# A fused feed-forward, Mamba and feed-forward kernel: the late rows' additions and fetches are put elsewhere in Mamba's first steps

## The chip, the cores and the metric

One core of one Trainium2 chip runs the whole program. The metric is the device time in microseconds, the median of three runs. TensorE (PE) multiplies matrices, VectorE (DVE) and ScalarE (ACT) do elementwise work, GpSimd (POOL) does small elementwise work and issues the indexed DMAs, SyncE (SP) issues the plain ones.

## What is computed

The input is 8 sequences of 1024 tokens of 128 numbers: 64 tiles of 128 tokens. Three blocks follow each other, all in float32:

```python
x = x + 0.5 * ffn(layernorm(x))      # 8 experts, the best 2 of each token
x = x + mamba(layernorm(x))          # Mamba with an MLP behind it
x = x + 0.5 * ffn(layernorm(x))      # the same experts
```

In `ffn` each token's two experts (128 to 512, ReLU, 512 to 128, with biases) are weighted by a softmax over their two scores. In `mamba` a projection gives z, x, B, C and dt; x, B and C go through a causal convolution of 4 taps and SiLU; then comes the state-space recurrence in chunks (a masked product within a chunk, a state that is carried between chunks), the output is gated by SiLU(z), normalised and projected; a gated MLP follows.

## The kernel before

**The experts** are run on sorted rows. The 64 tiles are dealt into three groups for each feed-forward; a group's rows are scattered to the DRAM tensor `xs` by indexed DMAs from GpSimd (`pos` holds the places), TensorE works through pairs of sorted tiles, the results go to `ys`, and GpSimd fetches two rows for each token (`fetch`, line 466: two indexed DMAs of 128 x 128 numbers for a tile). VectorE adds them to X with their weights (`add_rows`: lines 1653 and 1658, and for the first feed-forward the statistics in line 1469).

**Mamba** follows as a pipeline of steps, k = -1 to 18, each over a block of 4 tiles (QT = 4; chunks i = 0 to 3). Step k does chunk work of block k, prepares block k + 1 (projection, convolution, decays) and finishes blocks k - 1 to k - 3 (output projection, MLP). Each engine's order within a step is written out by hand in its own `step` function; engines meet at semaphores alone, and each engine's queue is worked off in order.

**The late rows.** The last group of the first feed-forward (c = 2, 24 tiles, in six groups of GTILES = 4) is added only in Mamba's steps 0 to 5: `gather_last(2, k)` on GpSimd issues the 8 fetches of one group in step k, `add_last(2, k)` on VectorE waits for all 8 and adds them at the end of the same step. The rows lie in a ring of two groups (RING = 2), so the fetches of group q wait for the additions of group q - 2. X's rows that are added here are those of the last blocks, which Mamba reads much later.

What the names of the steps are on each engine:

- GpSimd, from a step's start: `decay(k, 3)` (line 557, the rate products of chunk 3), `newton` (lines 545 to 548, twelve small instructions that wait for VectorE's `seed`, line 1868), `norm_h` (564), the fetches (466), `softplus_a` (513 to 517, waits for all four gate values of block k + 1, ScalarE's line 798), `residual` (570), `softplus_b` (522 to 537, waits for VectorE's reciprocal, line 1791), `decay(k + 1, 0)` to `decay(k + 1, 2)` (557). `decay(i)` has two buffers: for i = 2 it waits until TensorE has used the product of i = 0 (line 1224).
- VectorE, at a step's end: convolution (1779, 1781), `add_last`, `gated(k - 2, 1)` (line 1903: block 1 of the MLP's gated product, from a PSUM bank), then at the next step's start `norm_both` and `norm_one` (1754), `state` and `output` of chunk 3 (1842 to 1857), `gated(., 2)` (1903), `seed` (1864 to 1868). Earlier in a step: `join` (1894, waits for TensorE's output projection, 1287), `steps_r` (1790, 1791, waits for ScalarE's exponential of the softplus).
- ScalarE: `gate(k - 2, 3)` (line 848) waits for `gated(k - 2, 1)`; behind it come `copy_g` and `exp_r` (813), for which TensorE's decay products wait.
- TensorE, at a step's end: decay products (1224) between output projections (1287); the up products of the MLP (1312), of which the third waits for `gated(k - 2, 1)` and the fourth, the first work of the next step, for `gated(k - 2, 2)`.

Of the kernel before, what the change touches and what calls it, by code (L numbers as in the profile page):

```python
# [27 lines left out]
GROUPS = 3  # L28
# [6 lines left out]
GTILES = 4  # L35
RING = 2
# [4 lines left out]
SIZE = tuple(n for s in SIZES for n in s)  # L41
# [63 lines left out]
def wait(eng, sem, value):  # L105

    if isinstance(value, int) and value <= 0:
        return
    eng.wait_ge(sem, value)


def bc(ap, n):

    return ap.unsqueeze(2).to_broadcast([ap.shape[0], ap.shape[1], n])


def rep(ap, n):

    return ap.unsqueeze(1).to_broadcast([ap.shape[0], n, ap.shape[1]])


def macaron(nc, x, cst, small, wmam, w1p, w2p, b2p, out):
    ctx = ExitStack()
    with ctx:
# [194 lines left out]
        def last_rows(c, t):  # L319

            return GR[:, t % (RING * GTILES)] if c < GROUPS else GB[0][:, t]

        FIRST = 0
# [113 lines left out]
        def _(pool):  # L437
# [3 lines left out]
            def scatter(c, t0, t1):  # L441

                g = c % GROUPS
                if t0 == 0:
                    pool.wait_ge(placed, c + 1)
                    if g == 2:
                        pool.wait_ge(rider_xn, RIDE0[c // GROUPS + 1])
                    else:
                        pool.wait_ge(xn_ready, QUAD0[c + 1])
                    if c in STORE:  # L450
                        pool.wait_ge(s_zero[STORE.index(c)], DMAS)
                for t in range(t0, t1):
                    for w in range(2):
                        pool.indirect_dma_start(  # L454
                            out=xs[c], out_offset=bass.IndirectOffsetOnAxis(ap=pos[g][:, w, t:t + 1], axis=0),
                            in_=xn_tile(c, t), in_offset=None).then_inc(scattered[c], DMAS)

            def stored(c):

                for u in range(TR):  # L460
                    pool.wait_ge(slots_out[u], DMAS * PAIR0[c + 1] // TR)

            def fetch(c, t, rows, landed):

                for w in range(2):
                    pool.indirect_dma_start(  # L466
                        out=rows[:, w, :], out_offset=None, in_=ys[c],
                        in_offset=bass.IndirectOffsetOnAxis(ap=pos[c % GROUPS][:, w, t:t + 1], axis=0)
                    ).then_inc(landed, DMAS)
# [15 lines left out]
                for t in range(SIZE[c]):  # L485
                    fetch(c, t, GB[1][:, t], gathered_mid[t // GTILES])

            def gather_last(c, q):

                if q == 0:  # L490
                    stored(c)

                    pool.wait_ge(combined, BEGIN[c] + TILES * (c // GROUPS))
                    pool.wait_ge(scattered[c], DMAS * 2 * SIZE[c])
                if c < GROUPS and q >= RING:

                    pool.wait_ge(combined, BEGIN[c] + GTILES * (q - RING + 1))
                for t in range(GTILES * q, GTILES * (q + 1)):
                    fetch(c, t, last_rows(c, t), gathered_last[q])

            def hold(sem, value):


                if isinstance(value, int) and value <= 0:
                    return
                pool.wait_ge(sem, value)
                pool.sem_inc(pool_tick, 1)
# [33 lines left out]
            def newton(n):  # L541

                hold(m_seed, n)
                for it in range(3):
                    own.link(pool.tensor_tensor(NW, NY, NY, ALU.mult))
                    own.link(pool.tensor_tensor(NW, NW, NV, ALU.mult))
                    own.link(pool.tensor_scalar(NW, NW, -0.5, 1.5, ALU.mult, ALU.add))
                    last = pool.tensor_tensor(NY, NY, NW, ALU.mult)
                    if it < 2:
                        own.link(last)  # L550
                last.then_inc(m_nw, 1)

            def decay(k, u, i):

                hold(m_da, k + 1)
                hold(m_r, QT * k + i - 1)
                pool.tensor_tensor(SLH[i % 2], rep(TRI, HEADS), bc(DA[u][:, 4 * i:4 * i + 4], P), ALU.mult  # L557
                                   ).then_inc(m_sl, 1)

            def norm_h(k, u):  # L560
                hold(m_nw, k + 2)
                hold(m_h, k + 1)
                hold(m_hT, k)
                pool.tensor_tensor(HN, HH[u], bc(NY[:, QT:2 * QT], P), ALU.mult).then_inc(m_hn, 1)
# [25 lines left out]
            def step(k, u, ahead, now, roots, back2):  # L590
                v = 1 - u
                if now:
                    decay(k, u, 3)
                if k == QUADS - 2:
                    scatter(3, 0, 1)
                if roots and k < QUADS:
                    newton(k)
                if back2 and k < QUADS:
                    norm_h(k - 2, u)
                if 0 <= k - FIRST < SIZE[2] // GTILES:  # L600
                    gather_last(2, k - FIRST)
                if k == LATE:
                    ln_root(1, BEGIN[2], SIZE[2], 2)
                if k == ROUTE_AT - 1:
                    ln_root(2, BEGIN[3], SIZE[3], 1)
                if k == QUADS - 2:
                    scatter(3, 1, 4)
                if ahead:
                    softplus_a(k + 1, v)
                if back2:  # L610
                    residual(k - 2, u)
                if k == QUADS - 1:
                    scatter(3, 4, 6)
                    ln_root(3, BEGIN[4], SIZE[4], 1)
                if k >= QUADS - 1:
                    scatter(3, *SCATTERED_IN[k])
                if ahead:
                    softplus_b(k + 1, v)
                    decay(k + 1, v, 0)
                    decay(k + 1, v, 1)  # L620
                    decay(k + 1, v, 2)

            for f in range(2):
                c = GROUPS * f
                if f == 0:
                    scatter(c, 0, SIZE[c])
                scatter(c + 1, 0, SIZE[c + 1])
                gather_first(c)
                scatter(c + 2, 0, SIZE[c + 2])
                gather_mid(c + 1)  # L630
                if f == 1:
                    for q in range(SIZE[c + 2] // GTILES):
                        gather_last(c + 2, q)
                if f == 0:
                    pool.wait_ge(m_set, 1)
                    pool.wait_ge(rows_ready, PAIR0[GROUPS])
                    for i in range(4):
                        own.mark(pool.memset(CO[0][:, i:i + 1], 2.0 / (4 * i + 3)))
                        own.mark(pool.memset(CO[1][:, i:i + 1], 2.0 / (4 * i + 1)))
                    for k in range(-1, QUADS + 2):  # L640
                        step(k, k % 2, k < QUADS - 1, 0 <= k < QUADS, k >= 1, k >= 2)
# [820 lines left out]
        def _(dve):  # L1462
# [305 lines left out]
            def conv(k, u, b):  # L1768

                c = b  # L1770
                dve.wait_ge(m_xr, NX * k + b + 1)
                wait(dve, m_xc, QT * (k - 1) + b + 1)
                w = sm("convw")[:, 4 * b:4 * b + 4]
                if b == 0:
                    link(dve.tensor_scalar(CV[:, c, :], XR[u][:, b, 3:515], w[:, 3:4], None, ALU.mult))
                else:
                    dve.wait_ge(m_tap, (NX - 1) * k + b)
                for t in (0, 1):
                    link(dve.scalar_tensor_tensor(CV[:, c, :], XR[u][:, b, t:t + 512], w[:, t:t + 1],  # L1779
                                                  CV[:, c, :], ALU.mult, ALU.add))  # L1780
                dve.scalar_tensor_tensor(CV[:, c, :], XR[u][:, b, 2:514], w[:, 2:3],
                                         CV[:, c, :], ALU.mult, ALU.add).then_inc(m_cvd, 1)
# [115 lines left out]
            def gated(k, b):  # L1898
                if b == 0:
                    wait(dve, m_dn, k)  # L1900
                dve.wait_ge(m_sg, QT * k + b + 1)
                dve.wait_ge(m_up, QT * k + b + 1)
                dve.tensor_tensor(AT[:, b, :], psB[:, :], SG[b % 2], ALU.mult).then_inc(m_at, 1)  # L1903
# [20 lines left out]
            def step(k, u, ahead, now, back1, back2, back3):  # L1924
# [109 lines left out]
                    weigh_w(k, u, 3)  # L2034
                if ahead:
                    conv(n, v, 2)
                if 0 <= k - FIRST < SIZE[2] // GTILES:
                    add_last(2, k - FIRST)
                if k == -1:
                    norms(BEGIN[1], SIZE[1])  # L2040
                if back2:
                    gated(k - 2, 1)
                if k == QUADS + 1:
                    keep_logits(4, 0, SIZE[4] // GTILES)
                    chain(4, 0)
# [90 lines left out]
```

## Time and profile before

| | us |
|---|---|
| median of 3 runs | 1466.19 |
| lowest, highest | 1464.62, 1471.73 |
| the profiled execution | 1464.5 |
| its span in the trace | 1462.6 |
| its mean granted TensorE clock | 0.963 of full speed |

The span runs from the first to the last instruction in the trace; 1.9 us of the profiled execution lie around it. Mamba takes the middle of the span, from about 388 us to about 1099; its step 3 is the stretch from 534 to 575.

### The profile page before, as it was taken

What the parts mean: (1) busy time and instruction counts of PE and PEld (TensorE: products, weight loads), DVE (VectorE), ACT (ScalarE), POOL (GpSimd) and SP (SyncE); (2) the same over time, 40 slices, a digit from 0 to 9 for tenths busy, and PEclk for the clock granted to TensorE, in tenths of its full rate; (3) what the DMA queues carried; (4) which work ended last, traced back from release to release, by engine and by line L of the source; (5) the groups of instructions that cost most, each with busy time, mean ns of one, the idle gap of its engine ahead of it and who ended that gap; (6) DMA issues with size and microseconds to landing.
All of it is one profiled execution on the core that took longest, in us unless ns stands there. A gap on an engine that the chain in (4) does not pass through costs nothing. (4 is left out here: it accounts for less than half of the span.)

```text
span 1462.6 us, 32205 instructions
## 1 busy us (share of the span) xinstructions
PE 1273.3 (87%) x8731; PEld 1071.5 (73%) x8732; DVE 983.1 (67%) x3023; ACT 842.1 (58%) x2122; POOL 759.6 (52%) x1111
## 2 busy tenths in 40 slices
PE   4399999999777899999999999989888999998950
PEld 4399999999544566656667777666658999998950
DVE  7744554777476788898888788887737555455642
ACT  4256666666454555665667766566355666665620
POOL 1775657373154655555453333445760743774755
PEclk9999999999888899999999999999999999999985
DMA  9933334343000000000000000001011333442452
GB/s 344 381 104 102 107 108 118 90 121 99 19 15 15 15 10 9 13 15 2 1 2 1 1 2 1 1 5 69 33 55 48 110 102 93 123 121 84 124 155 70
DMA packets 120247, 105.66 MB, mean 72 GB/s; under 512 B 13616, under 2 KB 107824, under 8 KB 119600
## 3 DMA queue, kind: packets, MB, share of 16 engines
q1 hardware_dynamic: 103728, 70.49, 15.8%
q0 software_dynamic: 16384, 33.59, 7.8%
q8 instruction: 59, 0.97, 0.3%
q14 instruction: 76, 0.62, 0.1%
HBM read 49.50 MB, written 54.53 MB: 71 GB/s over the span
## 5 line engine op out<-in xcount | busy, mean ns | idle before, releaser
L466 POOL DMA_INDIRECT arena<-ys,pos x256 | 245.3, 958 | 178.0 <-DMA ys<-arena 101.8
L454 POOL DMA_INDIRECT xs<-arena,pos x256 | 247.4, 966 | 159.9 <-DVE pos L1576 83.7
L1082 PE MATMUL bank<-arena 128*128 128x128 f32 x2432 | 298.4, 276 | 2.1 <-ACT arena L696 2.1
L1107 PE MATMUL bank<-W,arena 128*128 x2432 | 297.6, 276 | 1.6 <-DVE arena L1625 1.6
L1082 PEld LDWEIGHTS bank<-arena 128*128 128x128 f32 x2432 | 285.3, 193 | 3.2 <-ACT arena L696 3.2
L1107 PEld LDWEIGHTS bank<-W,arena 128*128 128x128 f32 x2432 | 284.7, 193 | 1.9 <-issue 1.8
L1625 DVE TENSOR_SCALAR arena<-bank,arena 128x128 f32<-128x128 f32 x608 | 171.1, 344 | 150.4 <-PE bank L1082 106.5
L705 ACT ACTIVATE arena<-W 128x516 f32 x304 | 177.2, 641 | 64.7 <-ACT arena L711 35.3
L711 ACT ACTIVATE arena<-bank,arena 128x128 f32<-128x128 f32 x608 | 173.1, 375 | 2.5 <-PE bank L1082 2.5
L696 ACT ACTIVATE arena<-bank 128x256 f32<-128x256 f32 (+1 forms) x152 | 62.7, 412 | 172.7 <-PE bank L1066 138.3
L1645 DVE TENSOR_TENSOR arena<-bank,B 128x128 f32<-128x128 f32 x304 | 73.9, 284 | 73.1 <-PE bank L1107 68.8
L557 POOL TENSOR_TENSOR arena<-CST,arena 128x512 f32<-128x512 f32 x64 | 76.9, 1212 | 81.3 <-PE bank L1224 76.8
L1224 PE MATMUL bank<-arena,CST 128*128 128x512 f32 x128 | 68.5, 623 | 17.3 <-POOL arena L557 7.7
L1066 PE MATMUL bank<-CST,arena 128*128 128x128 f32 x304 | 59.7, 278 | 26.9 <-DMA arena<-xs 21.7
L1779 DVE SCALAR_TENSOR_TENSOR arena<-arena,SMALL 128x512 f32<-128x512 f32 x96 | 78.9, 822 | 2.5 <-ACT arena L790 0.2
L1256 PEld LDWEIGHTS bank<-arena 128*128 128x128 f32 x512 | 67.2, 199 | 13.8 <-issue 8.7
L1256 PE MATMUL bank<-arena 128*128 128x64 f32 x512 | 67.8, 277 | 9.9 <-DVE arena L1826 6.9
L1308 PE MATMUL bank<-arena,WMAM 128*128 128x512 f32 x128 | 68.7, 618 | 8.2 <-ACT arena L848 8.1
L848 ACT ACTIVATE arena<-bank 128x512 f32<-128x512 f32 x64 | 38.2, 597 | 62.6 <-PE bank L1308 51.7
L807 ACT ACTIVATE arena<-bank 128x512 f32<-128x512 f32 x64 | 38.3, 599 | 58.9 <-PE bank L1236 58.3
L1903 DVE TENSOR_TENSOR arena<-bank,arena 128x512 f32<-128x512 f32 x64 | 44.0, 688 | 39.3 <-PE bank L1312 37.7
L1312 PE MATMUL bank<-arena,WMAM 128*128 128x512 f32 x128 | 66.3, 599 | 3.9 <-DVE arena L1903 3.9
(272 smaller groups left out, 2345.4 us busy)
## 6 DMA issues: line engine op xcount, KB each, us to landing
arena<-xs SPq DMA_DIRECT2D x152, 128.0 KB
ys<-arena SPq DMA_DIRECT2D x152, 128.0 KB
xs<-arena SPq DMA_DIRECT2D x2, 3584.0 KB, 38.9
W<-w2p SPq DMA_DIRECT2D x2, 2048.0 KB, 12.1
xs<-arena SPq DMA_DIRECT2D x1, 4096.0 KB, 28.7
xs<-arena,pos POOLq DMA_INDIRECT x256, 2.2
arena<-ys,pos POOLq DMA_INDIRECT x256, 2.5
out<-X SPq DMA_DIRECT2D x6, 512.0 KB, 6.3
```

The lines of the kernel that those rows point to most:

```text
L454: pool.indirect_dma_start(out=xs[c], out_offset=bass.IndirectOffsetOnAxis(ap=pos[g][:, w, t:t + 1], axis=0), in_=xn_tile(c, t), in_offset= ...
L466: pool.indirect_dma_start(out=rows[:, w, :], out_offset=None, in_=ys[c], in_offset=bass.IndirectOffsetOnAxis(ap=pos[c % GROUPS][:, w, t:t ...
L557: pool.tensor_tensor(SLH[i % 2], rep(TRI, HEADS), bc(DA[u][:, 4 * i:4 * i + 4], P), ALU.mult).then_inc(m_sl, 1)
L705: act.activation(w1c[2 * r + a], W1[:, ds(e[a], 1), :], ACT.Copy).then_inc(w1_ready, 1)
L711: last = act.activation(Hh[par][:, h, 0:P], psHid[par][0][:, h * P:(h + 1) * P], ACT.Relu, bias=w1c[2 * r][:, HID + h:HID + h + 1])
L1082: last = pe.matmul(psHid[par][a][:, h * P:(h + 1) * P], w1c[2 * r + a][:, h * P:(h + 1) * P], xT[par][:, a * P:(a + 1) * P], start=True, s ...
L1107: last = pe.matmul(psOut[par][:, a * P:(a + 1) * P], Hh[par][:, h, a * P:(a + 1) * P], W2[:, ds(e[a], 1), h, :], start=(h == 0), stop=(h = ...
L1256: last = pe.matmul(psY[:, h * HD:(h + 1) * HD], MT[i % 2][:, h, :], XD[i % 2][:, h * HD:(h + 1) * HD], start=False, stop=(h == HEADS - 1))
L1308: pe.matmul(psA[:, :], wm("gate")[:, b * P:(b + 1) * P], HT, start=True, stop=True).then_inc(m_ga, 1)
L1625: last = dve.tensor_scalar(Hh[par][:, h, P:2 * P], psHid[par][1][:, h * P:(h + 1) * P], w1c[2 * r + 1][:, HID + h:HID + h + 1], 0.0, ALU.a ...
L1645: last = dve.tensor_tensor(Yb[r][:, a:a + 1, :], psOut[r % 2][:, a * P:(a + 1) * P].unsqueeze(1), B2[:, ds(e[a], 1), :], ALU.add)
L1779: link(dve.scalar_tensor_tensor(CV[:, c, :], XR[u][:, b, t:t + 512], w[:, t:t + 1], CV[:, c, :], ALU.mult, ALU.add))
```

## The change

On VectorE the additions of the late rows change places with the gated product of block 1. On GpSimd the eight fetches of a group are no longer issued in one run: two (tile 0) come ahead of the Newton iteration, four (tiles 1 and 2) stay where all eight were, and two (tile 3) are put between decays 1 and 2 of the next block. The second feed-forward's use of `gather_last` is as before.

```diff
-            def gather_last(c, q):
+            def gather_last(c, q, i0, i1):
 
-                if q == 0:
+                if q == 0 and i0 == 0:
                     stored(c)
...
-                if c < GROUPS and q >= RING:
+                if c < GROUPS and q >= RING and i0 == 0:
 
                     pool.wait_ge(combined, BEGIN[c] + GTILES * (q - RING + 1))
-                for t in range(GTILES * q, GTILES * (q + 1)):
+                for t in range(GTILES * q + i0, GTILES * q + i1):
                     fetch(c, t, last_rows(c, t), gathered_last[q])
...
                 if now:
                     decay(k, u, 3)
+                if 0 <= k - FIRST < SIZE[2] // GTILES:
+                    gather_last(2, k - FIRST, 0, 1)
...
                 if 0 <= k - FIRST < SIZE[2] // GTILES:
-                    gather_last(2, k - FIRST)
+                    gather_last(2, k - FIRST, 1, 3)
...
                     decay(k + 1, v, 0)
                     decay(k + 1, v, 1)
+                if 0 <= k - FIRST < SIZE[2] // GTILES:
+                    gather_last(2, k - FIRST, 3, GTILES)
+                if ahead:
                     decay(k + 1, v, 2)
...
                 if ahead:
                     conv(n, v, 2)
+                if back2:
+                    gated(k - 2, 1)
                 if 0 <= k - FIRST < SIZE[2] // GTILES:
                     add_last(2, k - FIRST)
                 if k == -1:
                     norms(BEGIN[1], SIZE[1])
-                if back2:
-                    gated(k - 2, 1)
```

The lines of VectorE, ScalarE and TensorE are numbered 5 higher in the changed kernel.

VectorE at the end of step 2, before. Line 1903 is the gated product, 1653, 1658 and 1469 are the additions and their statistics, 1754 the normalisations of the next step:

```order
L1779 SCALAR_TENSOR_TENSOR arena<-arena,SMALL 128x512 x2
L1781 SCALAR_TENSOR_TENSOR arena<-arena,SMALL 128x512
L1653 SCALAR_TENSOR_TENSOR X<-arena,wtop,X 128x128 x4
L1658 SCALAR_TENSOR_TENSOR X<-arena,wtop,X 128x128 x4
L1469 BN_STATS st<-X 128x6 x4
L1903 TENSOR_TENSOR arena<-bank,arena 128x512
L1754 TENSOR_SCALAR arena<-X,mean,rs 128x128 x8
```

And now, with the same operations five lines further down:

```order
L1784 SCALAR_TENSOR_TENSOR arena<-arena,SMALL 128x512 x2
L1786 SCALAR_TENSOR_TENSOR arena<-arena,SMALL 128x512
L1908 TENSOR_TENSOR arena<-bank,arena 128x512
L1658 SCALAR_TENSOR_TENSOR X<-arena,wtop,X 128x128 x4
L1663 SCALAR_TENSOR_TENSOR X<-arena,wtop,X 128x128 x4
L1474 BN_STATS st<-X 128x6 x4
L1759 TENSOR_SCALAR arena<-X,mean,rs 128x128 x8
```

The gated product has moved ahead of the additions; the normalisations stay behind both.

GpSimd around a step's end, before: the four decays (line 557), of which the last opens the next step, and the Newton iteration behind them:

```order
L536 TENSOR_TENSOR arena<-arena 128x16
L537 TENSOR_TENSOR arena<-arena,ANEG 128x16
L557 TENSOR_TENSOR arena<-CST,arena 128x512 x4
L545 TENSOR_TENSOR arena<-arena 128x8
L546 TENSOR_TENSOR arena<-arena 128x8
```

And now (these lines of GpSimd's kept their numbers):

```order
L536 TENSOR_TENSOR arena<-arena 128x16
L537 TENSOR_TENSOR arena<-arena,ANEG 128x16
L557 TENSOR_TENSOR arena<-CST,arena 128x512 x2
L466 DMA arena<-ys,pos 128x128 x2
L557 TENSOR_TENSOR arena<-CST,arena 128x512 x2
L466 DMA arena<-ys,pos 128x128 x2
L545 TENSOR_TENSOR arena<-arena 128x8
```

The first pair of fetches is the end of the step's group, the second pair the beginning of the next step's. Between the Newton iteration and the softplus, before and now, 8 fetches have become 4:

```order
L564 TENSOR_TENSOR arena<-arena 128x512
L466 DMA arena<-ys,pos 128x128 x8
L513 TENSOR_TENSOR arena<-arena,SMALL 128x16
L515 TENSOR_SCALAR arena<-arena 128x16
L516 TENSOR_SCALAR arena<-arena 128x16
```

```order
L564 TENSOR_TENSOR arena<-arena 128x512
L466 DMA arena<-ys,pos 128x128 x4
L513 TENSOR_TENSOR arena<-arena,SMALL 128x16
L515 TENSOR_SCALAR arena<-arena 128x16
L516 TENSOR_SCALAR arena<-arena 128x16
```

Nothing else has moved on these two engines; the orders of TensorE, ScalarE and SyncE are as they were.

## Rows read from the trace of the kernel before

**Rows 1.** The page: the span and the busy shares.
```profile
span 1462.6 us, 32205 instructions
...
PE 1273.3 (87%) x8731; PEld 1071.5 (73%) x8732; DVE 983.1 (67%) x3023; ACT 842.1 (58%) x2122; POOL 759.6 (52%) x1111
```

**Rows 2.** Timeline of GpSimd in step 3: start, duration, engine, line, operation.
```profile
540.60 1.04 POOL L466 DMA_INDIRECT arena<-ys,pos  x1
...
549.87 0.94 POOL L466 DMA_INDIRECT arena<-ys,pos  x1 [0.30 <-issue]
...
550.83 0.23 POOL L513 TENSOR_TENSOR arena<-arena,SMALL 128x16 f32<-128x16 f32 x1
...
552.68 1.27 POOL L570 TENSOR_TENSOR arena<-X,arena 128x512 f32<-128x512 f32 x1
...
561.29 3.01 POOL L557 TENSOR_TENSOR arena<-CST,arena 128x512 f32<-128x512 f32 x2 [0.27 <-POOL arena L537]
...
568.26 1.04 POOL L557 TENSOR_TENSOR arena<-CST,arena 128x512 f32<-128x512 f32 x1 [3.96 <-PE bank L1224]
```

**Rows 3.** Timeline of VectorE in step 3.
```profile
550.06 1.12 DVE L1894 SCALAR_TENSOR_TENSOR arena<-bank,arena 128x128 f32<-128x128 f32 x4 [0.29 <-issue]
...
553.00 0.98 DVE L1790 TENSOR_SCALAR arena<-arena 128x16 f32<-128x16 f32 x1 [0.36 <-ACT arena L833]
...
564.77 1.12 DVE L1653 SCALAR_TENSOR_TENSOR X<-arena,wtop,X 128x128 f32<-128x128 f32 x4
...
568.01 0.69 DVE L1903 TENSOR_TENSOR arena<-bank,arena 128x512 f32<-128x512 f32 x1
...
568.62 3.34 DVE L1754 TENSOR_SCALAR arena<-X,mean,rs 128x128 f32<-128x128 f32 x8
...
573.92 0.68 DVE L1903 TENSOR_TENSOR arena<-bank,arena 128x512 f32<-128x512 f32 x1
```

**Rows 4.** Timelines of ScalarE and TensorE in step 3.
```profile
549.63 0.38 ACT L798 ACTIVATE arena<-bank 128x256 f32<-128x256 f32 x1
...
568.80 0.60 ACT L848 ACTIVATE arena<-bank 128x512 f32<-128x512 f32 x1 [2.62 <-DVE arena L1903]
...
571.72 1.10 PE L1224 MATMUL bank<-arena,CST 128*128 128x512 f32 x2 [1.49 <-ACT arena L813]
...
573.10 1.02 PE L1224 MATMUL bank<-arena,CST 128*128 128x512 f32 x2
...
574.65 1.13 PE L1312 MATMUL bank<-arena,WMAM 128*128 128x512 f32 x2 [0.53 <-DVE arena L1903]
```

**Rows 5.** Timeline at the kernel's end: last fetch, and what waits for it.
```profile
1452.22 0.94 POOL L466 DMA_INDIRECT arena<-ys,pos  x1 [0.30 <-issue]
...
1454.68 1.14 DVE L1653 SCALAR_TENSOR_TENSOR X<-arena,wtop,X 128x128 f32<-128x128 f32 x4 [7.58 <-DMA arena<-ys,pos]
```

**Rows 6.** Timelines of steps 6 and 7, which fetch nothing.
```profile
691.09 2.14 DVE L1754 TENSOR_SCALAR arena<-X,mean,rs 128x128 f32<-128x128 f32 x8
...
714.36 0.38 ACT L798 ACTIVATE arena<-bank 128x256 f32<-128x256 f32 x1
...
715.01 0.22 POOL L513 TENSOR_TENSOR arena<-arena,SMALL 128x16 f32<-128x16 f32 x1 [9.83 <-ACT arena L798]
```

**Rows 7.** Timelines of GpSimd and VectorE in step 0.
```profile
437.46 2.78 POOL L557 TENSOR_TENSOR arena<-CST,arena 128x512 f32<-128x512 f32 x2 [0.27 <-POOL arena L537]
...
439.27 1.91 DVE L1653 SCALAR_TENSOR_TENSOR X<-arena,wtop,X 128x128 f32<-128x128 f32 x4
...
443.30 2.87 DVE L1754 TENSOR_SCALAR arena<-X,mean,rs 128x128 f32<-128x128 f32 x8
```

**Rows 8.** Two windows in step 13: busy time by engine, TensorE's granted clock.
```profile
core 0: us, PE busy (x) PEld busy (x) DVE busy (x) ACT busy (x) POOL busy (x), PEclk, DMA share, GB/s
959.00:962.00 3.00, 0.00 (x0) 0.00 (x0) 2.96 (x10) 0.86 (x2) 0.36 (x1) 1.00 0.00 0
...
963.00:966.00 3.00, 3.00 (x15) 2.91 (x14) 2.09 (x3) 2.15 (x3) 2.20 (x6) 0.50 0.03 8
```

More of the change, by code:

```diff
@@ L632, in _ @@
                     for q in range(SIZE[c + 2] // GTILES):
-                        gather_last(c + 2, q)
+                        gather_last(c + 2, q, 0, GTILES)
                 if f == 0:
```

## The prediction, made before the changed kernel ran

> **What bounds the kernel now.** Read the page first: TensorE is busy for 87% of 1462.6 us and VectorE for 67% [rows 1], but these are means over stages with different limits, and the change touches only steps 0 to 5 of Mamba. So I go to the timelines of one such step, 3, engine by engine; steps 2, 4 and 5 repeat its order and, but for the start of the softplus, its times within a few tenths.
>
> What the reader should see is a loop. VectorE waits for TensorE's last output projection at 550.06 (0.29 us of idle), then for ScalarE's exponential at 553.00 (0.36 us) [rows 3], and from there works without a stop to the gated product of block 2 of the step before, which starts at 573.92 and ends at 574.60. TensorE is through with the decay products at 574.12 and waits 0.53 us for that product before it may overwrite the bank (574.65) [rows 4]. From there on it works on, to the projection that VectorE's 550.06 waits for in the next step. So **in the second half of a fetching step VectorE is the limit**: all that pushes its 573.92 back pushes the whole loop back. GpSimd has one short piece in the loop: its eight fetches run from 540.60 to 550.81 and the softplus starts right behind them, at 550.83 [rows 2], though the last gate value it needs was ready at 550.01 [rows 4].
>
> **The change on VectorE.** The gated product of block 1 is moved ahead of the addition of the late rows. Before: additions from 564.77, product 568.01 to 568.70, normalisations from 568.62 [rows 3]. ScalarE's last gate waits 2.62 us for that product (568.80), and TensorE's decay product 2 waits 1.49 us for what ScalarE does behind it (571.72) [rows 4]. After, the product ends near 565.4 and both waits go. But nothing is gained by that alone: VectorE has the same work in another order, the normalisations still start at 568.6, and TensorE merely waits longer at its 574.65. I cost this half at nothing; its cover is VectorE's own busy stretch.
>
> **The change on GpSimd, front.** Only four fetches stand ahead of the softplus instead of eight, so it may start when the gate values are there. In step 7, which fetches nothing, it starts 0.27 us after the last of them ends (714.74 to 715.01) [rows 6]. For step 3 that gives 550.28, 0.55 us earlier. The residual addition behind it (552.68 to 553.95) ends earlier too; VectorE's 553.00 instruction, which takes 0.98 us and ends as this one does, is held by it [rows 2, 3]. VectorE is free 0.36 us before 553.00 and would be let through by the residual 0.6 us earlier. **Gain: 0.6 us in each of steps 2 to 5.** In steps 0 and 1 VectorE is not waiting there: none. The first pair of fetches is put ahead of the Newton iteration, where GpSimd waits for VectorE anyway: nothing.
>
> **The change on GpSimd, back.** The last pair of fetches now stands between decays 1 and 2. GpSimd idles 3.96 us there, waiting for TensorE [rows 2], so the pair, some 2.5 us, costs GpSimd nothing in steps 2 to 5. But it must also land. Before, the last fetch started at 549.87 and its rows were added at 564.77, with over 12 us to spare [rows 2, 3]. Now the earlier decays end at 564.30, the second of the pair starts about 1.5 us behind (two starts of a run are 1.3 us apart: 540.60 to 549.87 in seven), at 565.8. How long from its start to the data? At the kernel's end VectorE waits for just this: fetch at 1452.22, addition at 1454.68, so 2.46 us [rows 5]. The rows are there at 568.3. VectorE, with the product done at 565.4, **stands still for 2.9 us**, since the addition waits for all eight fetches of its group and everything else (normalisations, state, output, product 2) is queued behind it.
>
> The Trainium skill, DMA: Bandwidth & Descriptors, section "Anatomy of one DMA", gives a fixed cost of about 2.0 us, most of it completion, plus the bytes at 436 GB/s. For 64 KB that is an estimate of 2.15 us; by it the stall would be 0.3 us shorter in each of six steps and the sum 1.9 us smaller.
>
> **Contention.** VectorE and GpSimd slow each other. The eight normalisations take 3.34 us beside two decays of 1.04 us and 2.14 us alone [rows 2, 3, 6]: 1.2 us lost. Now the additions stand there. Four of them took 1.91 us instead of 1.12 in step 0, where a decay pair ran on for 0.97 us beside them (until 440.24) [rows 3, 7]: 0.8 lost in 1. Beside two decays that would be 1.7, so between 0 and 0.5 us more than now is lost; the additions being the nearer row, but their last part being statistics of one operand, I take 0.3. Steps 2 to 5: 2.9 + 0.3 - 0.6 = 2.6 us each, **10.4 us**.
>
> **Steps 0 and 1** have no gated product to fill time. In step 0 the decays end at 440.24, the data comes 4.0 us later, at 444.2, and VectorE is there at 439.27 [rows 7]: 4.9 us of stall. The contention of before (0.79 us on the additions, 2.87 - 2.14 = 0.73 on the normalisations) shrinks to about 0.8 us, as the decays run mostly in the stall; so 4.9 - 0.7 = 4.2 us. The pair pushes decay 2 back by some 0.7 us here, which this stall covers. Step 1 repeats step 0's rows 42.8 us later. **8.4 us.**
>
> **TensorE's clock.** Before product 2 TensorE now has nothing to do for some 5 us: it is through at about 572 and is let go near 577. In step 13 it stood still from 959 to 962, and in 963 to 966, fully busy, it had 0.50 of its clock, 1.2 GHz instead of 2.4 [rows 8]. Three microseconds of work at half rate cost 1.5 us. The new gap is longer than that one, and what follows it is dense work on the loop, so I take 1.5 us for each of the gaps that end steps 2 to 5: **6.0 us**, bounds 0 and 12 (if the low clock lasts twice as long each time). The gaps of steps 0 and 1 I cost at nothing more: between 0 and 1.5 us each.
>
> The Trainium skill, TensorE: Matmul & The Clock Gate, Part 1, says that the throttled state is the default and activity releases it; by it the gaps cost what stands above, without it the sum ends at 18.8 us.
>
> **Sum:** 8.4 + 10.4 + 6.0 = 24.8 us. On the profiled execution, 1464.5 us (span 1462.6 and 1.9 around it), that is 1489.3; it lay 1.7 below the median, so the forecast is **1491.0 us**.
>
> **Rivals.**
> A, stall without the clock: TensorE keeps 2.4 GHz through the gaps, as it does through today's short ones. 1466.2 + 18.8 = 1485.0.
> B, half of it: the stall is partly taken up in the next step, if the loop has slack that I don't see (the waits of 0.29 and 0.36 us say it has little) [rows 3]. About 1474.
> C, not slower: the rows land before VectorE reaches them. It decides at 1.1 us between the decays' end (564.30) and the addition, against the 4.0 I have; that would need a fetch that lands in well under a microsecond, or decays that end 3 us earlier. Then only the front counts: 4 x 0.6 = 2.4, 1463.8.
> D, faster: as C, and VectorE is not the limit behind the product, so that the 1.49 us of TensorE's wait in rows 4 come back in four steps too: 4 x (1.5 + 0.6) = 8.4, 1457.8. Against it: in rows 3 none of VectorE's rows from 564.77 to 573.92 has idle time ahead of it.
> That the change doesn't move what it says is excluded by the order of instructions shown above.
>
> **Chances.** Forecast 0.50, A 0.28, B 0.07, C 0.09, D 0.06. What a measurement of this kernel tells from no change is 0.5%, 7.3 us: forecast, A and B are slower (0.85), C is the same (0.09), D faster (0.06). The range leaves out C and D: from 1473 (B) to 1499 (each low clock twice as long in part, or the gaps of steps 0 and 1 costing as well).
>
> **What would show it.** Right: in steps 0 to 5 VectorE's additions (now lines 1658 and 1663) show idle time ended by a fetch, 4.9 us in two and 2.9 us in four; the softplus starts 0.3 us behind the last gate value; TensorE has a gap of about 5 us before line 1317's product, and a granted clock of 0.5 right behind it; steps 3 to 5 take about 4 us longer each, those from 7 on as long as before. Wrong: no such idle, steps no longer than now; or additions that wait while product 2 is not later, which would mean that the second half had slack.

## The result: 1506.6 us, 2.5% slower

The median of four runs is **1506.63 us** (1499.19 to 1510.67), beside 1466.53 for the kernel before (four runs, 1464.62 to 1471.73). The ratio is 1.0248, with a 95% interval of 1.0213 to 1.0282. The forecast was 1491.0 with a range up to 1499: the side was right, the loss is 40 us instead of 25.

The page of the profiled execution (1505.43 us; its mean granted clock is 0.939, before 0.963) has the busy times of before within 2 us on VectorE, ScalarE and GpSimd; TensorE's matmuls took 22 us more for the same 8731 of them [rows 1]:

```profile
span 1503.5 us, 32209 instructions
...
PE 1295.1 (86%) x8731; PEld 1089.4 (72%) x8732; DVE 984.3 (65%) x3023; ACT 842.5 (56%) x2122; POOL 757.9 (50%) x1111
```

The end of step 3 on VectorE (start, duration, engine, line, operation, and in brackets the idle time ahead), to be read beside [rows 3]:

```profile
582.07 0.68 DVE L1908 TENSOR_TENSOR arena<-bank,arena 128x512 f32<-128x512 f32 x1
585.79 2.58 DVE L1658 SCALAR_TENSOR_TENSOR X<-arena,wtop,X 128x128 f32<-128x128 f32 x4 [3.05 <-DMA arena<-ys,pos]
588.41 1.14 DVE L1663 SCALAR_TENSOR_TENSOR X<-arena,wtop,X 128x128 f32<-128x128 f32 x4
...
590.49 2.14 DVE L1759 TENSOR_SCALAR arena<-X,mean,rs 128x128 f32<-128x128 f32 x8
...
594.59 0.68 DVE L1908 TENSOR_TENSOR arena<-bank,arena 128x512 f32<-128x512 f32 x1
```

The same stretch on GpSimd: softplus, decays 0 and 1, the last pair of fetches, decays 2 and 3 [rows 2].

```profile
567.71 0.22 POOL L513 TENSOR_TENSOR arena<-arena,SMALL 128x16 f32<-128x16 f32 x1 [8.42 <-ACT arena L803]
...
578.59 3.01 POOL L557 TENSOR_TENSOR arena<-CST,arena 128x512 f32<-128x512 f32 x2 [0.27 <-POOL arena L537]
581.75 1.30 POOL L466 DMA_INDIRECT arena<-ys,pos  x1 [0.15 <-issue]
583.35 0.96 POOL L466 DMA_INDIRECT arena<-ys,pos  x1 [0.31 <-issue]
585.55 1.04 POOL L557 TENSOR_TENSOR arena<-CST,arena 128x512 f32<-128x512 f32 x1 [1.24 <-PE bank L1229]
586.85 1.05 POOL L557 TENSOR_TENSOR arena<-CST,arena 128x512 f32<-128x512 f32 x1 [0.26 <-PE bank L1229]
```

The fetch starts at 583.35 and lets VectorE go at 585.79, 2.44 us later; VectorE was free at 582.75 and stood still for 3.05 us.

TensorE there: the last decay product, then nothing, then product 2 [rows 4].

```profile
588.67 1.02 PE L1229 MATMUL bank<-arena,CST 128*128 128x512 f32 x2
595.33 2.08 PE L1317 MATMUL bank<-arena,WMAM 128*128 128x512 f32 x2 [5.63 <-DVE arena L1908]
...
600.71 4.38 PE L1323 MATMUL bank<-WMAM,arena 128*128 128x128 f32 x32
```

Busy time by engine in windows of that stretch, with TensorE's granted clock (PEclk):

```profile
core 0: us, PE busy (x) PEld busy (x) DVE busy (x) ACT busy (x) POOL busy (x), PEclk, DMA share, GB/s
...
590.00:594.00 4.00, 0.00 (x0) 0.00 (x0) 3.90 (x15) 0.00 (x0) 0.38 (x1) 0.73 0.06 16
594.00:598.00 4.00, 2.67 (x7) 1.64 (x8) 2.39 (x8) 1.48 (x4) 1.00 (x5) 0.50 0.00 0
598.00:602.00 4.00, 4.00 (x21) 4.00 (x21) 0.75 (x4) 1.04 (x4) 2.39 (x8) 0.50 0.01 4
602.00:606.00 4.00, 4.00 (x38) 4.00 (x37) 2.48 (x7) 0.67 (x2) 3.05 (x4) 0.99 0.12 33
```

Product 2 takes 2.08 us where it took 1.13 [rows 4]. From 594 to 602 TensorE is busy for 6.67 us at half its clock, 1.2 GHz instead of 2.4: 3.3 us lost, where the forecast had 1.5.

In step 0 the stall is 5.01 us, and TensorE's clock falls in a stretch where it fell before as well, for longer. VectorE's additions in the kernel after:

```profile
445.24 1.40 DVE L1658 SCALAR_TENSOR_TENSOR X<-arena,wtop,X 128x128 f32<-128x128 f32 x4 [5.01 <-DMA arena<-ys,pos]
```

The windows behind them, after:

```profile
448.00:456.00 8.00, 4.01 (x17) 3.54 (x17) 5.76 (x23) 1.59 (x5) 0.93 (x5) 0.74 0.03 8
456.00:464.00 8.00, 5.99 (x19) 4.59 (x19) 3.38 (x9) 3.46 (x7) 5.29 (x12) 0.50 0.06 16
464.00:472.00 8.00, 7.14 (x11) 3.70 (x12) 2.01 (x6) 2.41 (x9) 1.49 (x5) 0.50 0.06 16
```

and of the kernel before:

```profile
452.00:460.00 8.00, 5.65 (x19) 3.67 (x18) 2.73 (x7) 3.29 (x9) 5.24 (x10) 0.65 0.08 22
460.00:468.00 8.00, 7.47 (x29) 4.82 (x30) 4.34 (x9) 3.87 (x10) 5.83 (x9) 0.71 0.17 46
```

**Where the 40.9 us are.** The last instruction of `seed` (line 1868, now 1873) marks each step. The table gives the time from one mark to the next. The column "forecast" puts the prediction's terms where they fall: a gap that ends a step costs in the next one. "Filled", "next step" and "earlier" are experiments below.

| stretch | before | after | difference | forecast | filled | next step | earlier |
|---|---|---|---|---|---|---|---|
| start to mark 1 | 449.38 | 454.13 | +4.75 | +4.2 | 456.13 | 448.07 | 455.98 |
| step 1 | 42.80 | 48.97 | +6.17 | +4.2 | 44.55 | 41.81 | 46.04 |
| step 2 | 41.71 | 45.00 | +3.29 | +2.6 | 43.39 | 39.27 | 43.74 |
| step 3 | 41.30 | 47.76 | +6.46 | +4.1 | 44.53 | 39.93 | 45.48 |
| step 4 | 41.06 | 47.35 | +6.29 | +4.1 | 44.10 | 39.51 | 46.21 |
| step 5 | 41.40 | 46.24 | +4.84 | +4.1 | 44.43 | 39.88 | 45.63 |
| step 6 | 40.97 | 41.85 | +0.88 | +1.5 | 39.29 | 40.70 | 40.94 |
| mark 7 to the end | 764.0 | 772.2 | +8.2 | 0 | 765.9 | 763.7 | 765.4 |

So 7.9 us of the profile's miss of 16.1 (40.9 instead of 24.8) lie ahead of mark 7 and 8.2 behind it, where nothing was changed. Not all of the first row comes from Mamba either. At Mamba's start, near 381 us and ahead of all that was changed, the kernel after is already 0.8 us behind the kernel before and "filled" 2.9 us; the change itself gives 3.9 us in that row. A difference of 1 or 2 us there between two columns says nothing.

### The profile page after: what moved, and what is told of

It is laid out like the page before. It is cut to its first block and busy times, and to the rows that moved or that the text cites. A ratio compares the mean times of both kernels' runs of the same rounds, so it can differ in the third digit from the quotient of the medians.

```text
span 1503.5 us, 32209 instructions
## 1 busy us (share of the span) xinstructions
PE 1295.1 (86%) x8731; PEld 1089.4 (72%) x8732; DVE 984.3 (65%) x3023; ACT 842.5 (56%) x2122; POOL 757.9 (50%) x1111
## 5 line engine op out<-in xcount | busy, mean ns | idle before, releaser
L1317 PE MATMUL bank<-arena,WMAM 128*128 128x512 f32 x128 | 71.9, 645 | 24.6 <-DVE arena L1908 24.6
L1658 DVE SCALAR_TENSOR_TENSOR X<-arena,wtop,X 128x128 f32<-128x128 f32 x128 | 44.9, 392 | 58.5 <-DMA arena<-ys,pos 58.4
L1313 PE MATMUL bank<-arena,WMAM 128*128 128x512 f32 x128 | 71.5, 642 | 7.9 <-ACT arena L853 7.9
L812 ACT ACTIVATE arena<-bank 128x512 f32<-128x512 f32 x64 | 38.4, 599 | 70.9 <-PE bank L1241 70.5
```

Source lines behind the costliest of these rows:

```text
L1313: pe.matmul(psA[:, :], wm("gate")[:, b * P:(b + 1) * P], HT, start=True, stop=True).then_inc(m_ga, 1)
L1317: pe.matmul(psB[:, :], wm("up")[:, b * P:(b + 1) * P], HT, start=True, stop=True).then_inc(m_up, 1)
```

## Experiments

Each ratio is to the kernel before on the same chip.

**1. VectorE's half alone.** The kernel before with this:

```diff
+                if back2:
+                    gated(k - 2, 1)
                 if 0 <= k - FIRST < SIZE[2] // GTILES:
                     add_last(2, k - FIRST)
...
-                if back2:
-                    gated(k - 2, 1)
```

> VectorE's half of the change alone: the gated product of block 1 ahead of the additions, all eight fetches in one run as before. Theory (a late landing is the whole loss; VectorE has the same work in another order): within 2 us of the kernel before, 1464 to 1468, additions with no wait, ScalarE's gate no longer waiting 2.6 us for line 1903's product. Rival (the moved product itself costs, because the contention with GpSimd now falls on other instructions): 4 to 8 us slower. Rival (VectorE was not the limit): 1458.

Measured: 1470.37 us (ten runs, 1464.11 to 1477.0), ratio 1.0024 (1.0003 to 1.0045); the profiled execution 1464.1 beside the 1464.5 of before. VectorE in step 3:

```profile
564.84 0.68 DVE L1903 TENSOR_TENSOR arena<-bank,arena 128x512 f32<-128x512 f32 x1
565.44 1.12 DVE L1653 SCALAR_TENSOR_TENSOR X<-arena,wtop,X 128x128 f32<-128x128 f32 x4
...
568.68 3.35 DVE L1754 TENSOR_SCALAR arena<-X,mean,rs 128x128 f32<-128x128 f32 x8
573.99 0.68 DVE L1903 TENSOR_TENSOR arena<-bank,arena 128x512 f32<-128x512 f32 x1
```

and TensorE at product 2:

```profile
574.72 1.13 PE L1312 MATMUL bank<-arena,WMAM 128*128 128x512 f32 x2 [2.25 <-DVE arena L1903]
```

The product comes 3.2 us earlier, the normalisations where they came before, and TensorE's 1.49 + 0.53 us of waiting [rows 4] become 2.25 in one place. Steps 2 to 4 take 41.71, 41.30 and 41.08 us, as before. In the trace the half is worth nothing, as forecast. The median is 2 us above that of before on this chip (1468.29) and outside the 1464 to 1468 that were expected; four of the ten runs lie at 1475.6 to 1477.0 with a granted clock of 0.953 to 0.955, three at 1464.1 to 1466.3 with 0.962 to 0.964. A cost of the swap of up to 0.45% is not excluded.

TensorE's gap at the end of the next step, and the window behind it, for experiment 3:

```profile
615.80 1.13 PE L1312 MATMUL bank<-arena,WMAM 128*128 128x512 f32 x2 [2.26 <-DVE arena L1903]
```

```profile
616.00:620.00 4.00, 4.00 (x32) 3.52 (x32) 1.85 (x8) 1.86 (x5) 1.80 (x9) 1.00 0.00 0
```

**2. GpSimd's half alone.** The changed kernel with VectorE's old order (the diff of 1, backwards).

> GpSimd's half alone: fetches in three places, VectorE's order as before. Theory: nearly all of the loss, 1500 to 1510; the additions wait 4.9 us in steps 0 and 1 and 3.6 us in steps 2 to 5 (there is no product between), and the product's 0.7 us comes behind them, so the sum is that of the changed kernel within 3 us. Rival (the two halves do harm only together, as the product ahead uses up slack): clearly under 1490.

Measured: 1503.64 us (1502.74 to 1509.91), ratio 1.0251 (1.0223 to 1.0279): the whole loss. VectorE reaches the additions sooner and waits longer, 3.83 us in step 3 (3.75 to 4.76 in steps 2 to 5, where 3.6 were expected; 5.0 in steps 0 and 1):

```profile
586.26 2.40 DVE L1658 SCALAR_TENSOR_TENSOR X<-arena,wtop,X 128x128 f32<-128x128 f32 x4 [3.83 <-DMA arena<-ys,pos]
```

**3. Without the third place.** The changed kernel, with two fetches ahead of the Newton iteration and six behind it.

```diff
-                    gather_last(2, k - FIRST, 1, 3)
+                    gather_last(2, k - FIRST, 1, GTILES)
...
-                if 0 <= k - FIRST < SIZE[2] // GTILES:
-                    gather_last(2, k - FIRST, 3, GTILES)
```

> As the changed kernel, but the last pair of fetches stays with the middle ones: 2 ahead of the Newton iteration, 6 behind it, none between decays 1 and 2. Theory: the stall goes in all six steps and TensorE's low-clock stretches of steps 3 to 6 with it; 1462 to 1467, at best 1.5 us faster than before by the earlier softplus. Rival (the loss comes from fetches ahead of the Newton iteration, or from the moved product): 1480 or more.

Measured: 1475.18 us (ten runs, 1470.85 to 1477.93), ratio 1.0037 (1.002 to 1.0054). No addition waits for a fetch any more, so 31 us of the 40 hang on the last pair alone (1506.6 less 1475.2). Steps 2 to 4 take 41.53, 41.16 and 40.74 us, 0.1 to 0.3 less than before: that is the softplus that starts earlier, and it is less than the 0.6 forecast. VectorE there, behind the addition of TensorE's projection, which starts at 553.65:

```profile
555.82 1.36 DVE L1820 TENSOR_TENSOR arena<-arena 128x256 f32<-128x256 f32 x1
557.10 0.16 DVE L1793 TENSOR_SCALAR arena<-arena 128x16 f32<-128x16 f32 x1
```

The instruction for the softplus, which took 0.98 us beside GpSimd's residual [rows 3], takes 0.16 now; but the product ahead of it (line 1817 before, 0.42 us at 552.22) is held by the residual in its place and takes 1.36. From the addition to the end of the 128x16 instruction it is 3.61 us, before 3.92 (550.06 to 553.98): 0.3 us gained. But steps 5 and 6 take 44.29 and 42.49, where before has 41.40 and 40.97, which I had not expected. TensorE at the end of step 4 (mark 5 is at 619.39):

```profile
618.86 2.07 PE L1315 MATMUL bank<-arena,WMAM 128*128 128x512 f32 x2 [2.26 <-DVE arena L1906]
```

and the windows around it show why:

```profile
616.00:620.00 4.00, 1.74 (x4) 0.63 (x3) 3.36 (x12) 1.48 (x4) 1.22 (x3) 0.83 0.13 33
620.00:624.00 4.00, 4.00 (x18) 3.48 (x17) 0.96 (x3) 0.00 (x0) 2.03 (x11) 0.50 0.00 0
624.00:628.00 4.00, 4.00 (x32) 4.00 (x31) 1.94 (x5) 1.31 (x3) 3.18 (x4) 0.82 0.07 16
```

A gap of 2.26 us is followed by half the clock here; in experiment 1 the gap of 2.26 us at the same place (615.80) is not.

Mark 1, too, comes 3.8 us later than before (453.19 beside 449.38), though no addition waits. Ahead of the first of the additions the clock is low in a stretch in which the kernel before has all of it. Experiment 3, and the kernel before 1 us earlier:

```profile
417.00:427.00 10.00, 8.29 (x15) 4.27 (x15) 2.51 (x7) 3.89 (x12) 3.39 (x7) 0.51 0.10 26
```

```profile
416.00:426.00 10.00, 7.86 (x41) 5.39 (x40) 4.24 (x10) 6.55 (x17) 3.79 (x7) 1.00 0.10 27
```

So what this kernel keeps of the loss, 5 to 7 us by the runs on its chip, is falls of the clock by its trace. The expected 1462 to 1467 was missed; why these falls come is open.

**4. The gap filled.** The changed kernel, with decay product 3 done five times instead of once; the extra 3.6 us of matmuls a step write what the last one writes again, so the output is the same.

```diff
+                if i == 3 and 1 <= k <= 6:
+                    for _ in range(4):
+                        pe.matmul(R[:, :], LOW, SLH[i % 2].rearrange("p h l -> p (h l)"), start=True, stop=True)
                 pe.matmul(R[:, :], LOW, SLH[i % 2].rearrange("p h l -> p (h l)"), start=True, stop=True).then_inc(m_r, 1)
```

> The changed kernel with work added: in steps 0 to 5 TensorE repeats decay product 3 four times (4.1 us, same result, same bank) ahead of the one it signals, in the gap in which it waits for VectorE's product 2. The stall stays (5.0 us in two steps, 3.0 us in four). Theory (the low clock behind the gap is the part of the loss that was sized too small, 3 us a step and not 1.5): 12 to 20 us faster than the changed kernel, 1485 to 1495, granted clock 1.00 behind the gaps of steps 2 to 5. Rival (the clock is no part; the loop is longer for another reason): no faster than the changed kernel, or slower by what is added.

Measured: **1488.80 us** (1484.07 to 1490.52), ratio 1.014 (1.012 to 1.0159): 18 us less than the changed kernel (16 by the two ratios, each to before on its own chip), with more work. VectorE's stalls are still there, 23.2 us in all six steps beside 22.4 in the changed kernel. TensorE around the gap, with the repeats (1231) ahead of it:

```profile
581.42 3.60 PE L1231 MATMUL bank<-arena,CST 128*128 128x512 f32 x8
584.85 1.02 PE L1232 MATMUL bank<-arena,CST 128*128 128x512 f32 x2
588.07 1.13 PE L1320 MATMUL bank<-arena,WMAM 128*128 128x512 f32 x2 [2.19 <-DVE arena L1911]
...
590.86 3.74 PE L1326 MATMUL bank<-WMAM,arena 128*128 128x128 f32 x32
```

and the window behind it:

```profile
588.00:592.00 4.00, 3.93 (x30) 3.46 (x31) 1.85 (x9) 1.87 (x6) 1.61 (x8) 1.00 0.02 4
```

The gap is 2.19 us instead of 5.63, the clock 1.00 instead of 0.50, product 2 takes 1.13 us again. In the table, steps 1 to 6 take 16.9 us less than in the changed kernel, though the stalls are no shorter. (The profiled executions are 21.4 us apart; 6.3 of these lie behind mark 7, where the two programs are the same.) What stays in steps 3 to 5, 3.0 to 3.2 us each above before, is the stall without the clock; 2.6 was forecast.

**5. The additions in the next step.** The kernel before, with the additions of step k done in the first half of step k + 1, behind `sums`; the fetches stay in one run.

```diff
+                if 0 <= k - 1 - FIRST < SIZE[2] // GTILES:
+                    add_last(2, k - 1 - FIRST)
...
-                if 0 <= k - FIRST < SIZE[2] // GTILES:
-                    add_last(2, k - FIRST)
```

> The kernel before, with each group's additions moved from the end of step k into the first half of step k + 1, behind VectorE's copies of the sums, where it waits 1.5 us for ScalarE; fetches as before, landed since some 20 us. Theory (in a fetching step VectorE's second half is the limit, so 3.2 us less there is what the step gets shorter by, down to TensorE's own length of 38.7 us): steps 2 to 5 take 38.7 to 39.5 us instead of 41.3, 8 to 14 us faster in all, 1453 to 1460. Rival (TensorE and VectorE are in balance, or the additions delay the chunk work by as much): within 3 us of before.

Measured: **1455.87 us** (1454.83 to 1457.56), ratio 0.9917 (0.9898 to 0.9937), faster than the kernel before. VectorE at mark 4:

```profile
569.08 0.17 DVE L1868 TENSOR_SCALAR arena<-arena 128x8 int32<-128x8 int32 x1
569.78 0.69 DVE L1903 TENSOR_TENSOR arena<-bank,arena 128x512 f32<-128x512 f32 x1 [0.53 <-PE bank L1312]
...
570.75 1.12 DVE L1653 SCALAR_TENSOR_TENSOR X<-arena,wtop,X 128x128 f32<-128x128 f32 x4
571.91 1.14 DVE L1658 SCALAR_TENSOR_TENSOR X<-arena,wtop,X 128x128 f32<-128x128 f32 x4
```

The rows have long landed, and the 3.2 us of additions are no longer in the half of the step in which VectorE is the limit. Steps 2 to 5 take 39.3 to 39.9 us instead of 41.1 to 41.7; 38.7 to 39.5 were expected.

**6. The same with the fetches in three places.** As 5, with GpSimd and the product of block 1 as in the changed kernel.

> The change's three places for the fetches, with the additions moved into the next step as well, so that nothing waits for the last pair. Theory (the pair's place is harmful only because its group is added right behind it): no wait ahead of the additions, 1450 to 1460, at best 2 us faster than the same kernel with the fetches in one run. Rival (the fetches between decays cost by themselves, through GpSimd or the queue): 5 us or more slower than that one.

Measured: 1460.21 us (1458.63 to 1460.8), ratio 0.9944 (0.9926 to 0.9963). Steps 2 to 5 take 39.17, 39.99, 39.56 and 39.93 us, those of experiment 5 within 0.1. The last pair starts at the end of the step as in the changed kernel and costs nothing here: its place is harmful only to one who waits for it in the same step. The kernel is 4 us slower than experiment 5 all the same, where at best 2 us faster were expected. That is close to the rival's 5 us, but it does not lie in the steps that the rival means: 3.3 us of it are behind mark 7 (767.0 us, experiment 5 763.7), with falls of the clock that experiment 5 lacks (0.57 from 800 to 804), and 1.1 are in step 1.

**7. The pair earlier.** The changed kernel, with the last pair between decays 0 and 1.

```diff
                     decay(k + 1, v, 0)
-                    decay(k + 1, v, 1)
                 if 0 <= k - FIRST < SIZE[2] // GTILES:
                     gather_last(2, k - FIRST, 3, GTILES)
                 if ahead:
+                    decay(k + 1, v, 1)
                     decay(k + 1, v, 2)
```

> The changed kernel with the last pair one decay earlier, between decays 0 and 1. Theory (stall = landing less VectorE's arrival): the pair is issued one decay of about 1.5 us earlier, so the additions wait 3.4 us in steps 0 and 1 and 1.5 us in steps 2 to 5, 12.8 us in place of 22; 1485 to 1498, at the lower end if TensorE's shorter gap lets it keep its clock. Rival (a fetch in mid decays costs a fixed amount wherever it stands): as the changed kernel.

Measured: 1491.84 us (1485.13 to 1494.89), ratio 1.0151 (1.0116 to 1.0187). The stalls are 3.82 and 3.72 us in steps 0 and 1 and 2.38 to 2.53 in steps 2 to 5, larger than expected. VectorE in step 3:

```profile
577.96 0.68 DVE L1908 TENSOR_TENSOR arena<-bank,arena 128x512 f32<-128x512 f32 x1
581.10 1.14 DVE L1658 SCALAR_TENSOR_TENSOR X<-arena,wtop,X 128x128 f32<-128x128 f32 x4 [2.45 <-DMA arena<-ys,pos]
582.27 2.66 DVE L1663 SCALAR_TENSOR_TENSOR X<-arena,wtop,X 128x128 f32<-128x128 f32 x4
```

The last fetch starts at 578.46 and its data comes 2.64 us later, 0.2 more than in the kernel after. And VectorE arrives sooner behind the start of the decays, 3.50 us (575.14 to 578.64) instead of 4.16 (578.59 to 582.75), so that a pair which is issued one decay earlier has gained only 0.8 us on it. All six stalls together are 17.4 us, 5.0 less than the 22.4 of the kernel after, yet the kernel is 15 us faster: to mark 7 the table gives 7.3 us less and from there on 6.8 less, and what is more than the stalls fits the clock: 0.951 of full speed over the kernel instead of 0.939.

**8. Experiment 3 with a little filling.** As 3, with decay product 3 done twice.

> The variant with 2 fetches ahead of the Newton iteration and 6 behind it, and TensorE repeating decay product 3 once (1.0 us, same result) in steps 0 to 5, in its wait for VectorE's product 2. Theory (that variant's 7 us against the kernel before are low-clock stretches that come by chance of phase, not a longer loop): within 3 us of the kernel before, 1464 to 1471. Rival (the moved fetches or the moved product lengthen the loop): 1473 or more, as without the repeat.

Measured: 1471.65 us (ten runs, 1466.59 to 1474.03), ratio 1.0016 (1.0002 to 1.0031). Steps 5 and 6 take 41.11 and 39.30 us instead of 44.29 and 42.49, and the clock stayed up behind the four gaps of steps 2 to 5, now 1.4 us long. That it is the added product which keeps it up is not shown: experiment 1 kept its clock behind gaps of 2.26 us without it. The median lies just above the expected 1464 to 1471. Of the 6.4 us that these two steps gain, the medians show 3.5: in the profiled execution the stretch from mark 7 to the end takes 771.9 us, 5.2 more than in experiment 3, with the same instructions.

## Why the prediction was right and wrong

**The swap on VectorE** costs nothing: right by the trace (experiment 1); its runs leave up to 0.45% open.

**The fetches' wait**: right. 2.9 us were forecast for steps 2 to 5 and the trace has 3.05 to 3.16; 4.9 for steps 0 and 1, and it has 5.01 and 4.94. The second of the pair starts 1.75 us behind the decays' end (581.60), not 1.5, and the data comes 2.44 us behind its start, not 2.46. By the Trainium skill, DMA: Bandwidth & Descriptors, section "Anatomy of one DMA", an estimate of 2.15 us; the trace is nearer to the row of the kernel's end [rows 5].

**Contention**: right in its sum. The additions with their statistics take 4.70 us (585.79 to 590.49) instead of 3.24 (564.77 to 568.01), the normalisations 2.14 instead of 3.34 [rows 3]: 0.26 us more, 0.3 forecast.

**The front gain** was half or less of what I took: the softplus is let go by the last gate value, as forecast, but a step gains 0.1 to 0.3 us by it and not 0.6 (experiment 3). I had seen that the residual holds VectorE, but not that moving it earlier puts it beside another instruction of VectorE's, which it holds as long (0.42 to 1.36 us). This is 1.2 to 2 us over four steps. The Trainium skill, GPSIMD Engine Reference, section 8, has the two engines share their SBUF interfaces, with contention for VectorE's instructions in a 2-port performance mode or with two inputs from SBUF. The product of two operands agrees; for the 128x16 instruction with one operand, which took 0.98 us instead of 0.16, no run here shows in which mode it ran.

**The step that failed is TensorE's clock**, as a size. I took 1.5 us for each of the four gaps that end steps 2 to 5, 6.0 in all, and nothing for those of steps 0 and 1. The row it came from was read rightly but is of another gap: in step 13 TensorE idled for 3.62 us, and the low stretch behind it ended after 3.4 us (963 to 966.4), 1.7 us lost. The gaps now are 5.6 us, and the low stretch behind the one of step 3 lasts until 602, with 6.7 us of dense work at half rate, 3.3 us lost. Filling these four gaps is worth 3.2, 3.3, 1.8 and 2.6 us in steps 3 to 6 (experiment 4), 10.9 us where I had 6.0, within my upper bound of 12.

Experiment 4 gives 16.9 us over steps 1 to 6, with 4.4 and 1.6 in steps 1 and 2. That is more than the change cost by the clock, since the kernel before has falls of its own there, which I had not looked for and which the filling removes as well. An estimate from windows of 1 us each: TensorE's busy time, times what was missing of the clock, by the steps of the table:

| | step 1 | 2 | 3 | 4 | 5 | 6 |
|---|---|---|---|---|---|---|
| before | 4.3 | 4.2 | 0 | 0 | 0 | 1.7 |
| after | 8.8 | 4.7 | 3.5 | 3.2 | 1.8 | 2.6 |
| filled | 1.6 | 1.7 | 0 | 0 | 0 | 0 |

One of the falls of before, in step 6:

```profile
679.00:683.00 4.00, 3.76 (x12) 2.79 (x13) 3.48 (x8) 2.04 (x3) 3.04 (x8) 0.59 0.02 4
```

So the change added some 14 us of lost TensorE time. In steps 3 to 5, where before has no fall, the filled kernel splits the loss cleanly: 3.0 to 3.2 us a step of stall and 1.8 to 3.3 of clock. In step 1, TensorE's low stretch lasts from 452 to 473, where it was 454 to 465, but not all that TensorE loses there reaches the step, which is 6.2 us longer, with 4.2 forecast for its stall alone.

Only with the long gaps did a fall come each time. The kernel after, experiment 2 and experiment 7 have twelve gaps of 4.4 to 5.6 us at the ends of steps 2 to 5, and a fall comes with every one. Experiments 1, 3, 4 and 8 have sixteen of 1.4 to 2.3 us there, and it comes with two.

Rival A (the stall without the clock, 1485.0) is nearly what experiment 4 built, and it measured 1488.8. B is refuted: in steps 3 to 5 of experiment 4 the waits of 3.2 us are passed on almost whole, 3.0 to 3.2 us. Rival A's premise that the clock stays up through the gaps of before held only in part, as the table shows. C and D are refuted by the waits themselves. The Trainium skill, TensorE: Matmul & The Clock Gate, Part 1, has the throttled state as the default and activity as what releases it; that more matmuls made this kernel 18 us faster agrees.

**The 8.2 us behind mark 7** were in no term. By the trace they are falls of the clock too, in places where the work is the same: step 10 takes 41.66 us in the kernel after and 40.00 before, with the same instructions in the same order, and the clock is 0.50 there from 882 to 884. In the ten profiles, whose program is the same there, the stretch from mark 7 to the end takes 763.7 to 772.2 us; both kernels at the upper end (after, and experiment 8) have one long fall near the end of Mamba. The window there in the kernel after, where step 16 took 25.38 us instead of 20.99:

```profile
1096.00:1108.00 12.00, 11.08 (x36) 7.62 (x34) 1.82 (x5) 4.70 (x12) 9.57 (x10) 0.57 0.13 51
```

Whether such a fall comes seems to hang on when the kernel reaches the place; that is argued, not shown. I have not found what sets it, and it is why differences of 4 us between kernels (experiments 3, 5, 6, 8) are not explained to the last.

## What to carry to other kernels

A transfer that is moved to a cheap place in its issuer's queue must be costed from the side of who waits: start of the last issue, plus the time to the data in this trace (2.4 us here), against the moment at which the waiting engine arrives. Here a stall of 3 us on VectorE that left TensorE idle for 5.6 was paid twice, once as the stall and once as 1.8 to 3.3 us lost to matmuls at 1.2 GHz behind it. The second price must be taken from a gap of the same length, over its whole low stretch, and the windows of the kernel before must be searched for falls that it already has. If the late work is not needed soon, give its waiter more distance (a step, here) instead of giving the issuer a better place: that gained 0.8%.

## What the runs showed of the chip that I had not expected

- Adding 3.6 us of needless matmuls in each of six gaps made the kernel 18 us faster (1506.6 to 1488.8); behind the four of steps 2 to 5 the clock stayed at 1.00.
- Steps with the same instructions take one of two times, by whether the clock falls in them: 40.00 or 41.66 us (step 10), 40.44 or 42.12 (step 9). Two gaps of 2.26 us at the same place (experiments 1 and 3) were followed by 1.00 and by 0.50.
- VectorE's four additions of 128 x 128 take 1.12 us alone and 2.58 beside two decays of GpSimd.
